# Unread TensorE products ahead of and between the first raw scores, a third score bank, raw scores over 72 rows

## The diff under test

Four unread fp32 products follow the last values of the first stage. In the softmax stage three unread products follow each pair of the 26 leading raw products from the second pair on. The banks of shifted scores are three, taken in turn; the turned maxima, which had a bank of their own, take a place in this turn, and each place waits for whatever read the bank three places earlier. The sum of denominators (`SPREAD`) moves to a raw bank. The last groups no longer use the free raw banks for scores. Raw products run over 72 rows in place of 96.

```diff
--- before.py
+++ after.py
@@ -1002,11 +1002,11 @@
                     last = pe.matmul(A[1][:, :], qw[:, c, :], feat_own[:, c, :], start=(c == 0), stop=False)
                 last.then_inc(own_early, 1)
 
-            def keep_busy(n):
+            def keep_busy(n, moving, into):
 
                 pe.wait_ge(hidden_ready, STEPS * FC)
                 for _ in range(n):
-                    pe.matmul(A[0][:, :], kw[:, 0, :], feat_own[:, 0, :], start=True, stop=True)
+                    pe.matmul(into[:, :], kw[:, 0, :], moving[:, 0, :], start=True, stop=True)
 
             def turn_last():
                 for t in range(NT):
@@ -1152,11 +1152,12 @@
             for g in range(STEPS):
                 body(g, g == 0, g == STEPS - 1)
             own_queries_early()
-            keep_busy(3)
+            keep_busy(3, feat_own, A[0])
             turn_last()
             own_queries()
             project(A[0][:, :], lambda c: kw[:, c, :], lambda c: feat3[:, c, :], proj_full)
             last_values()
+            keep_busy(4, feat3, U)
 
 
 TG = 1
@@ -1179,8 +1180,8 @@
 LAST = 32
 
 GROWTH = 6
-
-TAIL = H * KEY_TILES - LEAD - GROWTH + PARTIALS
+RAMP_FILL = 3
+
 
 TWO_MINUS_ONES = -(1 + 0xBF80 / 2 ** 23)
 
@@ -1193,6 +1194,24 @@
     else:
         tile, half = divmod(u, 2)
     return g, tile, half
+
+
+def turned_ahead_of(r):
+
+    quad, i = divmod(r, PARTIALS)
+    grows = quad % 2 and quad // 2 < GROWTH
+    k = quad * PARTIALS + LEAD + min(quad // 2, GROWTH) + (0, 1, 3, 5 if grows else 4)[i]
+    return sum(TG * RAWS * (g + 1) + 2 * after(g) - 1 < k for g in range(GROUPS))
+
+
+def score_slot(r):
+
+    return r + turned_ahead_of(r)
+
+
+def turn_slot(g):
+
+    return g + sum(turned_ahead_of(r) <= g for r in range(H * KEY_TILES))
 
 
 def after(h):
@@ -1273,19 +1292,20 @@
         last_out = sb("last_out", [P, NT, LAST])
 
         S1 = [ps(f"raw{i}", [P, 1024]) for i in range(2)]
-        S2 = [ps(f"shifted{i}", [P, 512]) for i in range(2)]
+        S2 = [ps(f"shifted{i}", [P, 512]) for i in range(3)]
         AV = ps("av", [P, 512])
-        SPREAD = ps("spread_den", [P, 512])[0:EARLY, :]
-        TR = SPREAD[0:PARTS * TG * NT, 0:P // 2].bitcast(BF16)
+        SPREAD = S1[1][0:EARLY, 512:1024]
+
+        def turned_tops(g):
+
+            return S2[turn_slot(g) % 3][0:PARTS * TG * NT, 0:P // 2].bitcast(BF16)
 
         LAST_SUM = [S1[0][:, i * 512:i * 512 + NT * VW].rearrange("p (t w) -> p t w", t=NT) for i in range(LATE_HEADS)]
         LAST_TURNED = S1[1][P - LAST:P, 0:ST]
 
         def score_bank(r):
 
-            if r < TAIL:
-                return S2[r % 2][:, :]
-            return (S2[0][:, :], S2[1][:, :], S1[1][:, 0:512], S1[1][:, 512:1024])[r % 4]
+            return S2[score_slot(r) % 3][:, :]
 
         stack_ld = hand.stack_ld
         shift_ld = [sem(f"shift_ld{i}") for i in range(2)]
@@ -1447,7 +1467,7 @@
                 v.wait_ge(tops_turned, g + 1)
                 if g >= 2:
                     v.wait_ge(shift_ld[g % 2], g // 2 * 16)
-                v.tensor_copy(top_rows[:, g % 2, :], TR[:, :]).then_inc(rows_ready, 1)
+                v.tensor_copy(top_rows[:, g % 2, :], turned_tops(g)).then_inc(rows_ready, 1)
 
             def early_outputs():
                 v.wait_ge(den_ld, 16)
@@ -1540,18 +1560,26 @@
                     pe.wait_ge(hand.last_keys_ld, 16 * 2)
                 if part == 0 and unit >= 2:
                     pe.wait_ge(raw_taken, unit - 1)
-                last = pe.matmul(S1[unit % 2][:, part * 512:(part + 1) * 512], qs[0:ROWS, h % KEY_SETS, tile * P:(tile + 1) * P],
-                                 ks[0:ROWS, h % KEY_SETS, quarter * 512:(quarter + 1) * 512], start=True, stop=True)
+                last = pe.matmul(S1[unit % 2][:, part * 512:(part + 1) * 512], qs[0:STACK, h % KEY_SETS, tile * P:(tile + 1) * P],
+                                 ks[0:STACK, h % KEY_SETS, quarter * 512:(quarter + 1) * 512], start=True, stop=True)
                 if part:
                     last.then_inc(raw_full, 1)
 
+            def wait_for_slot(n):
+
+                for g in range(GROUPS):
+                    if turn_slot(g) == n - 3:
+                        pe.wait_ge(rows_ready, g + 1)
+                for r in range(H * KEY_TILES):
+                    if score_slot(r) == n - 3:
+                        pe.wait_ge(exp_done, r + 1)
+
             def turn_tops(g):
                 pe.wait_ge(tops_ready, g + 1)
-                if g:
-                    pe.wait_ge(rows_ready, g)
-                else:
+                if g == 0:
                     pe.wait_ge(b_made, 2)
-                pe.transpose(TR[:, :], top_parts[:, :, :].rearrange("p i c -> p (i c)"), identb[:, :]).then_inc(tops_turned, 1)
+                wait_for_slot(turn_slot(g))
+                pe.transpose(turned_tops(g), top_parts[:, :, :].rearrange("p i c -> p (i c)"), identb[:, :]).then_inc(tops_turned, 1)
 
             def raw_and_turn(k):
                 raw(k)
@@ -1564,12 +1592,7 @@
                 if c == 0 and h % TG == 0:
                     g = h // TG
                     pe.wait_ge(shift_ld[g % 2], (g // 2 + 1) * 16)
-                if r >= TAIL + 4:
-                    pe.wait_ge(exp_done, r - 3)
-                elif r >= TAIL + 2:
-                    pe.wait_ge(raw_taken, H * UNITS)
-                elif r >= 2:
-                    pe.wait_ge(exp_done, r - 1)
+                wait_for_slot(score_slot(r))
                 pe.matmul(score_bank(r), ks[0:ROWS, h % KEY_SETS, c * P:(c + 1) * P], qs[0:ROWS, h % KEY_SETS, :],
                           start=True, stop=True).then_inc(shifted_full, 1)
 
@@ -1585,8 +1608,15 @@
                                      pt[:, r % (2 * PARTIALS), :], start=(quad == 0), stop=(quad == QUADS - 1))
                 last.then_inc(av_quad, 1)
 
+            def keep_busy(n, rows, h):
+
+                for _ in range(n):
+                    pe.matmul(S2[1][:, :], ks[0:rows, h % KEY_SETS, 0:P], qs[0:rows, h % KEY_SETS, :], start=True, stop=True)
+
             for k in range(LEAD):
                 raw_and_turn(k)
+                if k % 2 and k >= 3:
+                    keep_busy(RAMP_FILL, STACK, 0)
             for k in range(H * QUADS):
 
                 at = k * PARTIALS
@@ -1620,25 +1650,19 @@
 
             pe.wait_ge(heads_made, 3)
             pe.wait_ge(den_ready, 1)
-            pe.wait_ge(rows_ready, GROUPS)
+            pe.wait_ge(raw_taken, H * UNITS)
             pe.matmul(SPREAD, heads[:, :], den[:, 0, :], start=True, stop=True).then_inc(den_spread, 1)
-            def keep_busy(n):
-
-                pe.wait_ge(exp_done, H * KEY_TILES)
-                for _ in range(n):
-                    pe.matmul(S2[1][:, :], ks[0:ROWS, (H - 1) % KEY_SETS, 0:P], qs[0:ROWS, (H - 1) % KEY_SETS, :],
-                              start=True, stop=True)
-
             sum_last(0)
             weigh(H * QUADS - 1)
-            keep_busy(2)
+            pe.wait_ge(exp_done, H * KEY_TILES)
+            keep_busy(2, ROWS, H - 1)
             sum_last(1)
-            keep_busy(4)
+            keep_busy(4, ROWS, H - 1)
             pe.wait_ge(last_ready, LATE_HEADS)
             for t in range(NT):
                 last = pe.matmul(LAST_TURNED[:, t * P:(t + 1) * P], last_out[:, t, :], ec.ident[:, :], start=True, stop=True)
             last.then_inc(last_turned, 1)
-            keep_busy(4)
+            keep_busy(4, ROWS, H - 1)
 
 
 def experts_stage(nc, scratch, ec, hand, w1, w2, out):
```

## The program it belongs to

```python
x = _layernorm(x + _L0_attn_ref(x, ...))          # linear attention, feed-forward
Q = (hs @ q_w + q_b).reshape(B, S, H, HD).transpose(0, 2, 1, 3)
K = (hs @ k_w + k_b).reshape(B, S, H, KPH).transpose(0, 2, 1, 3)
V = (hs @ v_w + v_b).reshape(B, S, H, KPH).transpose(0, 2, 1, 3)
scores = jnp.einsum('bhsk,bhtk->bhst', Q[..., :KPH], K) / math.sqrt(KPH)
attn = jax.nn.softmax(scores, axis=-1)
ao = jnp.einsum('bhst,bhtv->bhsv', attn, V)
```

## Baseline

| what | value |
|---|---|
| median of 3 runs | 849.62 us (849.51 to 850.12) |
| the profiled execution | 851.37 us, span 848.5 us (core 2, the slowest) |
| spans of the 8 cores | 841.8 to 848.5 us |
| TensorE busy over the span | 801.7 us, 94% |
| granted TensorE clock of core 2: 520 to 524 us, 528 to 552 us, 552 to 556 us, 556 to 700 us | 1.00, 0.50, 0.62, 1.00 |
| maximum of a raw unit on VectorE (L1436), mean | 1218 ns, 128 of them |
| exponential of a shifted product on ScalarE (L1520), mean | 598 ns |
| TensorE busy, 600 to 660 us | 60.0 of 60 us |

### Profiler output for the unedited kernel

How to read it: one execution, slowest core, us unless ns; L and a number is a source line. 1 busy time by engine, 2 the same in 40 slices (tenths; PEclk the granted TensorE clock), 3 DMA queues, 4 the chain that set the end, 5 groups by cost and what they waited for, 6 DMA issues and landing times. The chain is left out here.

```text
span 848.5 us, 13521 instructions; the slowest of 8 cores (841.8 to 848.5 us)
## 1 busy us (share of the span) xinstructions
PE 801.7 (94%) x5338; PEld 567.9 (67%) x5338; DVE 504.8 (59%) x955; ACT 358.2 (42%) x606; POOL 166.0 (20%) x249
## 2 busy tenths in 40 slices
PE   3999999999999999999999897899999999999897
PEld 2788878788879788888788783122222222389797
DVE  5643564554564554564544557867888887375455
ACT  2731144611263412274322221266777777642121
POOL 2452020003020000010300101047888001100001
PEclk9999999999999999999999998599999999999999
DMA  7510000002010000010000012243343110200000
GB/s 167 149 54 26 1 18 33 1 2 9 2 63 19 1 1 2 13 44 1 30 1 2 1 45 56 72 117 93 124 142 93 35 34 22 53 1 1 1 1 25
DMA packets 20733, 32.98 MB, mean 39 GB/s; under 512 B 7633, under 2 KB 13993, under 8 KB 20417
## 3 DMA queue, kind: packets, MB, share of 16 engines
q0 software_dynamic: 4832, 16.46, 6.7%
q1 hardware_dynamic: 14399, 15.31, 6.6%
q10 hardware_dynamic: 1440, 0.36, 0.5%
HBM read 27.43 MB, written 4.57 MB: 38 GB/s over the span
## 5 line engine op out<-in xcount | busy, mean ns | idle before, releaser
L1436 DVE TENSOR_REDUCE tops<-raw 128x1 f32<-128x1024 f32 x128 | 151.8, 1218 | 35.3 <-PE raw L1543 35.3
L1520 ACT ACTIVATE pt<-shifted 128x512 f32<-128x512 f32 x242 | 132.6, 598 | 45.6 <-PE shifted L1573 44.9
L1543 PE MATMUL raw<-ks,qs 96*128 96x512 bf16 x256 | 95.2, 416 | 10.2 <-PEq L115 4.2
L1573 PE MATMUL shifted<-qs,ks 96*128 96x512 bf16 x242 | 93.8, 394 | 1.2 <-DMA qs<-top_rows 0.6
L1573 PEld LDWEIGHTS shifted<-qs,ks 96*128 96x128 bf16 x242 | 23.0, 98 | 95.9 <-ACT pt L1520 72.0
L958 PE MATMUL num_den<-vt,work 128*128 128x65 f32 x512 | 71.2, 262 | 0.0
L1584 PE MATMUL av<-pt,v_all 128*9 128x512 f32 x512 | 67.8, 602 | 0.1
L958 PEld LDWEIGHTS num_den<-vt,work 128*128 128x128 f32 x512 | 67.3, 192 | 0.0
L848 PE MATMUL upd<-wo,work 128*128 128x256 f32 x256 | 58.0, 379 | 0.8 <-ACT work L771 0.8
L955 PE MATMUL num_den<-state,qT 128*128 128x130 f32 x256 | 55.4, 298 | 1.0 <-ACT work L790 1.0
L490 DVE TENSOR_TENSOR work<-kq,causal 128x512 f32<-128x512 f32 x64 | 41.1, 684 | 21.8 <-PE kq L919 21.8
(11 more groups left out here) (243 smaller groups left out, 1388.4 us busy)
## 6 DMA issues: line engine op xcount, KB each, us to landing
w_in<-in_L_ffn_w POOLq DMA_DIRECT2D x16, 512.0 KB, 4.8
ks<-k_parts SPq DMA_DIRECT2D x12, 288.0 KB
x<-in_x POOLq DMA_DIRECT2D x4, 512.0 KB, 4.4
x<-in_L_attn_Wf POOLq DMA_DIRECT2D x4, 512.0 KB, 4.4
x_norm<-in_x POOLq DMA_DIRECT2D x3, 512.0 KB, 5.1
k_parts<-parts SPq DMA_DIRECT2D x12, 128.0 KB, 2.4
qs<-q_parts SPq DMA_DIRECT2D x15, 72.0 KB
kT<-in_L_attn_Wk SPq DMA_DIRECT2D x1, 1024.0 KB, 9.7
```

The lines of the kernel that those rows point to most:

```text
L1436: v.tensor_reduce(tops[:, g % 2, tile, half:half + 1], S1[u % 2][:, :], axis=AX.X, op=ALU.max)\
L1520: s.activation(pt[:, r % (2 * PARTIALS), :], score_bank(r), ACT.Exp, scale=KPH ** -0.5).then_inc(exp_done, 1)
L1543: last = pe.matmul(S1[unit % 2][:, part * 512:(part + 1) * 512], qs[0:ROWS, h % KEY_SETS, tile * P:(tile + 1) * P], ks[0:ROWS, h % KEY_SET ...
L1573: pe.matmul(score_bank(r), ks[0:ROWS, h % KEY_SETS, c * P:(c + 1) * P], qs[0:ROWS, h % KEY_SETS, :], start=True, stop=True).then_inc(shift ...
```

## Expected

TensorE was taken to pace the softmax stage, its start limited by the clock at 0.50. Gains of 5.1, 2.2 and some 0.5 us made 849.6 - 7.8, about 842 us; expected 842.0 us, within 838.5 to 846.5.

## On the chip

New time over old: 1.0113, so slower.

The changed kernel takes 859.7 us (median of 8 runs) against 850.37 us for the kernel before on the same chips: the ratio is 1.0113, 95% interval 1.0098 to 1.0127. It is slower by about 9.6 us.

What follows compares the result with a forecast made beforehand.

Steps and rivals of the forecast that it cites:

- The four products ahead of the stage: Softmax stage's start: unread products of about 0.9 us each fill TensorE's 4.23 us wait, ending before the new stage can begin.
- Five products at full clock: Between first raw products: two raw and three unread take 1.1 us against a 1.22 us maximum; VectorE still sets the pace.
- The rival that was named: Wait for keys, some 1.5 us: clock falls, nine sets take 2.1 us instead of 1.2; near 855 us; slower 0.09.
- Rows 72 to 95 left out: Raw products of the softmax stage: leaving these rows out changes no duration, so 0 us.
- A clock that holds: First three groups behind the first shifted product: 2.4, 3.0 and 2.9 us instead of 13.45 us together, a 5.1 us gain.
- The third bank brings 2.2 us in the steady groups: Steady softmax groups: the fourth shifted product no longer waits, saving 0.04 us in each of 56 groups.
- 0.5 us in the groups without raw products: Softmax groups without raw products: removing the fourth shifted product's wait was to gain some 0.5 us there too.

## Looking back

### Why the prediction was wrong

The forecast was 842.0 us, a gain of 0.9%, by a clock that holds through the start of the softmax stage (5.1 us) and a third bank (2.7 us). The measured time is 859.7 us, a loss of 1.13%.

**The main cause is that TensorE's clock falls to half in the middle of the first raw products, and that the unread products between them then set the pace.** In the changed kernel a pair of raw products with its three unread ones takes 2.14 us there, against 1.22 us for the maximum that VectorE takes from it, and the first shifted product comes 21.4 us after the first raw one instead of 16.4 (medians of the cores). With the unread products between the raw ones taken out, and the clock falling all the same, it came after 16.0 us, and the kernel took 855.3 us. With raw and unread products over 96 rows instead of 72 the clock held on five cores of eight, it came after 16.3 us, and the one execution that counts took 848.07 us.

The third bank is the second part, and the two do not add up on the slowest core. With 72 rows and nothing else changed the kernel took 850.0 us; with the third bank as well, and no unread products, 855.4 us; with the unread products and the banks of before 859.3 us; with both, 859.4 us by the same count (the kernel before took 849.3 to 850.1 us beside them). For the median core the same four are 846.2, 848.9, 851.9 and 853.6 us.

Step by step:

- *The four products ahead of the stage bridge the 4.2 us gap at its start.* Right. The clock was 1.00 there, where it had been 0.50. They pay for nothing by themselves: with them and nothing between the raw products the clock fell at 526.6 to 530.6 us, and the median core ended at 848.2 us against 848.9 without them.
- *Five products at full clock take 1.1 us, less than a maximum, so TensorE stays busy and its clock high.* This step failed. The arithmetic was right as long as the clock held, and TensorE was busy for 3.59 and 3.86 of 4 us, but being busy did not hold the clock. It fell near 537 us on five cores, at the end of their wait for keys (1.78 us on the slowest core), on one at 534.2 us, and on two already at 528 to 529 us, ahead of that wait. The rival that was named, a fall at the wait for keys, has the mechanism (2.1 us a set) and the side right. It had the cause only in part: with 96 rows the clock held over single waits of 1.60 and 1.66 us, with 72 rows it fell at waits of 1.63 and 1.65 us. Its 855 us is made of nine slow sets, 8.1 us, of which 5.0 us came, and of a gain by the bank that did not come.
- *Rows 72 to 95 left out change no duration.* Right for the single product (0.22 us at full clock either way), and wrong for the stage, because the rows changed the clock. Two kernels with the third bank, with all the unread products and with keys as both operands of those between the raw ones, differ in nothing but 72 or 96 rows in the raw products and in these: with 72 all eight cores lost the clock, for 20.5 to 34.1 us; with 96 five kept it and three lost it for 3.4 to 6.8 us, and the cores ended at 850.1 to 861.3 and at 839.9 to 846.3 us. The same shows in when the clock came back. With 96 rows, with three banks or two, six of sixteen cores lost it, and all six had it back ahead of their first shifted product; with 72 rows 23 of 24 lost it and had it back only 9 to 11 us behind that product, though TensorE was nearly always busy in between. With 96 rows in the raw products alone the low clock lasted 0 to 23.9 us. In the kernel before, 72 rows in place of 96 lengthened the low clock from a median of 23.9 to 27.3 us. I had put the rows aside in one sentence; together with the unread products they decided the loss at the start.
- *A clock that holds brings 5.1 us behind the first shifted product.* Mis-sized. With the unread products, the banks of before and 96 rows the clock was at 1.00 from the first shifted product on, and the way from it to the last raw product took 168.1 us against 170.8, so 2.7 us. The first three groups took 9.65 us (core 2 of that kernel: 2.3, 3.9 and 3.4 us) where the sum had 8.3 us (2.4, 3.0 and 2.9): raw products waited there, up to 0.33 us each, for VectorE's maxima. And the 13.45 us of before were read from core 2, whose low clock lasted 30.7 us, while on four of the eight cores it lasted 20.5 us and the three groups 10.9 to 11.1 us. The metric is the slowest core, too: that kernel took 848.9 us, and its ratio is 0.9992 (0.9966 to 1.0018), since in its profiled execution five cores still lost the clock at the stage's start or end, for 3.4 to 13.7 us.
- *The third bank brings 2.2 us in the steady groups.* Right: from the first shifted to the last raw product 166.2 us with three banks and 168.1 with two, both at 96 rows and with the clock at 1.00 all along this stretch, so 1.9 us.
- *And 0.5 us in the groups without raw products.* This failed, with the wrong sign. The kernel before used four banks there, which the diff takes away: with three a group takes 2.38 us instead of 1.95, the stage's end 20.9 us instead of 18.7, and the sum over the early heads begins another 0.4 us later. That is 2.6 us lost against 1.9 won.
- *Not foreseen:* on the slowest core of the changed kernel the clock fell once more at 742.3 us, and the last products of the stage took 12.4 us instead of 8.0.

For the slowest cores of the two profiles: +4.9 (start), -1.5 (steady groups), +2.6 (end, three banks), +4.4 (clock at the end) make 10.4 of the 10.2 us between 848.5 and 858.7 us, within the rounding of such marks.

Stretches of core 3 of the changed kernel (columns: start and end, length, busy us of TensorE, its weight loads, VectorE, ScalarE and GpSimd, TensorE's granted clock, DMA share, GB/s):

```profile
524.00:528.00 4.00, 3.19 (x11) 1.16 (x10) 2.06 (x4) 1.28 (x1) 0.50 (x2) 1.00 0.84 264
528.00:532.00 4.00, 3.76 (x12) 1.24 (x11) 3.46 (x4) 0.20 (x1) 0.56 (x1) 0.66 0.28 72
532.00:536.00 4.00, 4.00 (x11) 1.40 (x10) 2.18 (x3) 0.06 (x1) 0.00 (x0) 0.50 0.84 240
544.00:548.00 4.00, 4.00 (x11) 1.48 (x10) 1.95 (x2) 0.00 (x0) 0.00 (x0) 0.50 0.02 5
```

From 532 to 552 us this core was busy for 19.55 of 20 us, with raw and unread products of 72 rows and one turning of maxima among them; the clock came back at 563.4 us, when shifted products of 96 rows and the weighing had been running since 552.6 us. The Trainium skill (TensorE: Matmul & The Clock Gate, "What's actually happening") says that the gate follows how busy the engine has been recently. By the engine's busy time these rows do not agree with it. The runs show that the rows matter; they do not show how the chip takes them into account.

What stays open: the fall near 730 to 745 us. It was seen on 1 to 3 cores in five of the six profiles with three banks, and on 2 cores in one of the four with two banks (the kernel before among them), so the banks are not its only cause, and no run here took it apart. Open too is what the rest of the bank's cost to the slowest core is made of. Whether more unread products across the wait for the keys would hold the clock at 72 rows was not tried.

### What to carry to other kernels

Unread products that keep TensorE's clock up are a bet on the clock: price them at both clocks, and put them only where the engine has slack at the half clock too (here 2.14 us against 1.22 us), or the loss of the clock is paid twice. Count the rows of a product when the clock is in question, even though a single product takes the same time with fewer. Before a buffer is added in one stretch, look at what the old scheme had in the other stretches: here four banks became three. And a gain that a change brings to the median core (843.8 against 845.4 us) is no gain in the time of the slowest of eight while the clock still falls on some of them.

### What the runs showed of the hardware

- Matmuls of 72 rows left the granted clock at 0.50 for up to 34.1 us, with TensorE busy for 19.55 of the 20 us from 532 us; with 96 rows in the same places the low clock of this stretch lasted at most 6.8 us, and at most 10.2 us with two banks of shifted scores.
- The clock fell at the end of a TensorE idle of 1.78 us behind products of 72 rows; it did not at one of 1.02 us with one of 0.64 us shortly behind it, among products of 96 rows, where the engine was busy for 2.33 of 4 us; in the same stretch of a kernel with 72 rows it was busy for 2.67 us, and the clock fell. In one piece, waits of 1.60 and 1.66 us among products of 96 rows left the clock at 1.00, and waits of 1.63 and 1.65 us among products of 72 rows came with its fall. The rows do not decide alone: behind a wait of 1.90 us among 96 rows the clock was low for 6.8 us, and one core with 72 rows kept it over waits of 0.81 and 0.86 us.
- The fall differs from core to core in the same execution: with two banks of shifted scores, the unread products and 72 rows seven cores lost the clock and one kept it, and their spans lay between 840.0 and 856.5 us.
